# Layer-0 attention: relative products in 32x32 tiles, a quarter of the replicated queries, upper queries first

### What is the reference?

```python
q = (layernorm(x) @ Wq.T + bq)   # 16 heads of 8
k = (ctx @ Wk.T + bk)
v = (ctx @ Wv.T + bv)
QEr = einsum('bhsd,ld->bhsl', q, Er)
Srel = _skew(QEr)          # pad one column, reshape, drop one row
attn = softmax(where(causal, (q @ k.T + Srel) / sqrt(8), -inf))
x = x + attn @ v
x = x + moe0(layernorm(x))   # top 2 of 16 experts
x = x + decoder(layernorm(x), ctx)   # k2, v2 of its cross attention come from ctx
x = x + moe1(x)
```

### What does the change do?

A block of 16 queries is taken as 4 groups of 4. The score tile's partitions are now (group, head, query in the group). `rep_q` repeats a head's queries on 4 places instead of 16, within each quarter of 32 partitions; quarter g holds the queries of group g. A relative product, 128x128 before, becomes four on the 32x32 tiles of the array's diagonal. The masking passes are a quarter as wide, 64 columns a head. The lower pairs compute 128 keys, whatever their place. The pairs run 4 to 7 and then 0 to 3, and the residual and layer norm of the upper 128 tokens come between the last pairs. k and v of the cross attention are computed between pairs instead of behind them. ctx is turned in a bank of its own and copied by VectorE instead of ScalarE, ahead of the queries. Each k_stack load becomes three, one per copy, with 4 KB rows.

```diff
+QUAD = 4
+SHIFTS = BLK // QUAD
+HALF = PAIRS // 2
+PAIR_ORDER = (*range(HALF, PAIRS), *range(HALF))
+RELW = SEQ - BLK + P
...
-    rep = [("rep", b, h) for h in range(HEADS)]
-    return ([("load", b, None), ("stat", b, "X"), ("wide", b, 0), ("wide", b, 1), ("norm", b, ("X", None)),
-             ("wide", b, 2), ("wide", b, 3), ("turn", b, None), ("q0", b, None)] + rep[0:4] + [("ctx", b, None)] + rep[4:6]
-            + [("k0", b, None)] + rep[6:8] + [("v", b, 0), ("v_aug", b, 0)] + rep[8:]
-            + [("pair", b, s) for s in range(PAIRS + 3)]
-            + [("x1", b, "attention"), ("stat", b, "X1"), ("k", b, 2), ("v", b, 2), ("norm", b, ("X1", None)),
-               ("split", b, "k"), ("v_aug", b, 2), ("turn", b, None), ("base", b, "X1"), ("route", b, 0)]
+    pairs = [("pair", b, i) for i in range(PAIRS + 3)]
+    return ([("load", b, None), ("stat", b, "X"), ("wide", b, None), ("norm", b, ("X", None)), ("turn", b, None), ("ctx", b, None),
+             ("q0", b, None)] + [("rep", b, h) for h in range(HEADS)] + [("k0", b, None), ("v", b, 0), ("v_aug", b, 0)]
+            + pairs[0:2] + [("k", b, 2), ("split", b, "k")] + pairs[2:4] + [("v", b, 2), ("v_aug", b, 2)] + pairs[4:PAIRS]
+            + [("x1", 1, "attention")] + pairs[PAIRS:PAIRS + 1] + [("stat", 1, "X1")]
+            + pairs[PAIRS + 1:PAIRS + 2] + [("norm", 1, ("X1", None)), ("turn", 1, None)] + pairs[PAIRS + 2:]
+            + [("x1", 0, "attention"), ("stat", 0, "X1"), ("norm", 0, ("X1", None)), ("turn", 0, None), ("base", b, "X1"),
+               ("route", b, 0)]
...
-                              ap=[[0, PARTS], [n, PARTS * DH], [1, n // 2]])
-                load(k_stack[:, a - 1, HEADS // 2 * half:HEADS // 2 * (half + 1), :], src, k_stacked[a - 1][half])
+                              ap=[[n, PARTS * DH], [1, n // 2]])
+                for copy in range(PARTS):
+                    rows_ = slice(PARTS * DH * copy, PARTS * DH * (copy + 1))
+                    load(k_stack[rows_, a - 1, HEADS // 2 * half:HEADS // 2 * (half + 1), :].rearrange("p h t -> p (h t)"), src,
+                         k_stacked[a - 1][half])
...
-                bank_ = REP_BANKS[h // 2 % len(REP_BANKS)]
-                if h % 2 == 0:
+                bank_ = REP_BANKS[h // GROUP]
+                lo = BLOCKS * SHIFTS * (h % GROUP)
+                if h == 0:
+                    pe.wait_ge(wq_spread, 1)
+                if h % GROUP == 0:
                     free(bank_)
-                    pe.wait_ge(wq_spread, h // 4 + 1)
-                ins = pe.matmul(bank_[:, SEQ * (h % 2):SEQ * (h % 2 + 1)], wq_rep[:, h, :, :].rearrange("p r d -> p (r d)"),
-                                xT[:, :], start=True, stop=True)
-                if h % 2:
+                tokens = xT[:, :].rearrange("p (a g r) -> p a g r", g=QUAD, r=SHIFTS)
+                for g in range(QUAD):
+                    ins = pe.matmul(bank_[32 * g:32 * (g + 1), lo:lo + BLOCKS * SHIFTS],
+                                    wq_rep[:, h, :, :].rearrange("p r d -> p (r d)"), tokens[:, :, g, :], start=True, stop=True)
+                if h % GROUP == GROUP - 1:
                     ins.then_inc(rep_mm, 1)
                     read_by(bank_, (rep_ready, h + 1))
 
-            def pair(s, vs):
-
-                if s < PAIRS:
+            def pair(i, vs):
+
+                if i < PAIRS:
+                    s = PAIR_ORDER[i]
...
-                            pe.matmul(banks[hg][:, SEQ * pos:SEQ * pos + w], rep_q[:, a, P * hg:P * (hg + 1)], er_s[:, at:at + w],
-                                      start=pos == 0, stop=False)
+                            for g in range(QUAD):
+                                mine = slice(32 * g, 32 * (g + 1))
+                                pe.matmul(banks[hg][mine, SEQ * pos:SEQ * pos + w],
+                                          rep_q[mine, a, HG * hg:HG * (hg + 1), :].rearrange("p h r -> p (h r)"),
+                                          er_s[mine, at:at + w], start=pos == 0, stop=False)
                     for pos in range(2):
-                        hi = SEQ * pos + w
-                        lo = hi - BLK * (2 - pos)
+                        lo, hi = SEQ * pos + BLK * (2 * s + pos), SEQ * pos + w
...
-                for k, head in enumerate((h - 1, h)):
-                    t.done(v.scalar_tensor_tensor(out=rep_q[:, :, BLK * head:BLK * (head + 1)],
-                                                  in0=bank_[:, SEQ * k:SEQ * (k + 1)].rearrange("p (a r) -> p a r", r=BLK),
-                                                  scalar=col[:, COL_BQR + head:COL_BQR + head + 1], in1=mine,
-                                                  op0=ALU.add, op1=ALU.mult), rep_ready)
-
-            def pair(s):
-
-                if s < PAIRS:
-                    w = pair_width(s)
+                if h % GROUP == 0:
+                    v.wait_ge(rep_mm, h // GROUP + 1)
+                lo = BLOCKS * SHIFTS * (h % GROUP)
+                mine = col[:, COL_ROW:COL_ROW + SHIFTS].unsqueeze(1).to_broadcast([P, BLOCKS, SHIFTS])
+                t.done(v.scalar_tensor_tensor(out=rep_q[:, :, h, :],
+                                              in0=REP_BANKS[h // GROUP][:, lo:lo + BLOCKS * SHIFTS].rearrange("p (a r) -> p a r", r=SHIFTS),
+                                              scalar=col[:, COL_BQR + h:COL_BQR + h + 1], in1=mine,
+                                              op0=ALU.add, op1=ALU.mult), rep_ready)
...
-            return 2 * BLK * (s + 1)
-
-        def pair_slot(s, hg, pos):
-            return 4 * (s % 2) + 2 * hg + pos
-
-        def pair_turns(s):
-
-            return [(s, 0, 0)] if s < PAIRS // 2 else [(2 * s - PAIRS // 2, 1, 0), (2 * s - PAIRS // 2 + 1, 2, 1)]
-
-        def pair_turns_before(s):
-            return s if s < PAIRS // 2 else 2 * s - PAIRS // 2
+            return P if s < HALF else 2 * BLK * (s + 1)
+
+        def pair_slot(i, hg, pos):
+            return 4 * (i % 2) + 2 * hg + pos
+
+        def pair_turns(i):
+
+            return [(2 * i, 1, 0), (2 * i + 1, 2, 1)] if i < HALF else [(i + HALF, 0, 0)]
+
+        def pair_turns_before(i):
+            return 2 * i if i < HALF else i + HALF
+
+        def pair_tile(q):
+
+            return 1 - q // 2
...
+            def widen():
+
+                v.wait_ge(wq_in, 16)
+                once = wa_s[:, W_Q[0], :].rearrange("p (h d) -> p h d", d=DH)
+                t.done(v.tensor_copy(wq_rep[:, :, :, :], once.unsqueeze(2).to_broadcast([P, HEADS, SHIFTS, DH])), wq_spread)
...
+            def take_ctx():
+                v.wait_ge(ctx_turned, 1)
+                t.done(v.tensor_copy(ctxT[:, :], CTX_BANK[:, 0:SEQ]), ctx_read)
```

More of the change, by code:

```diff
@@ L196, in number @@
 def number(merged):
-    counter = {"ctx": "turns", "turn": "turns", "turn_a": "turns", "m0": "m0 of", "m1": "m1 of"}
+    counter = {"turn": "turns", "turn_a": "turns", "m0": "m0 of", "m1": "m1 of"}
     n, run, first, out = defaultdict(int), {}, {}, []
@@ L227, in __call__ @@
     def __call__(self, kind, b):
-        return max(self.of[kind, b], self.of[kind, ALL])
+        return max(self.of[kind, k] for k in ((*range(TILES), ALL) if b == ALL else (b, ALL)))
 TURNS = [
@@ L264, in build @@
         er_s = sb("er_s", [P, RELW])
-        own_q = sb("own_q", [P, BLOCKS, HG, BLK])
+        own_q = sb("own_q", [P, BLOCKS, QUAD, HG, SHIFTS])
         k_nat = sb("k_nat", [P, SEQ])
         idt_b = sb("idt_b", [P, P], BF16)
-        causal = sb("causal", [P, 2 * BLK], BF16)
+        causal = sb("causal", [P, P], BF16)
         pT0 = sb("pT0", [P, 3, 8, SEQ])
@@ L650, in own_queries @@
                 act.wait_ge(q_nat_mm, 1)
+                tokens = Y[:, 0:SEQ].rearrange("p (a g r) -> p a g r", g=QUAD, r=SHIFTS)
                 for k in range(HG):
-                    t.done(act.activation(own_q[:, :, k, :], Y[:, 0:SEQ].rearrange("p (a r) -> p a r", r=BLK), ACT.Identity,
+                    t.done(act.activation(own_q[:, :, :, k, :], tokens, ACT.Identity,
                                           bias=col[:, COL_BQH + k:COL_BQH + k + 1], scale=col[:, COL_OWN + k:COL_OWN + k + 1]),
@@ L654, in own_queries, with pair @@
                            own_ready)
-            def pair(s):
-                if s < PAIRS:
-                    if s == 0:
+            def pair(i):
+                if i < PAIRS:
+                    if i == 0:
                         act.wait_ge(p0_clear, 1)
-                    if s >= 2:
-                        act.wait_ge(pair_turned, pair_turns_before(s - 1))
-                    w = pair_width(s)
+                    if i >= 2:
+                        act.wait_ge(pair_turned, pair_turns_before(i - 1))
+                    w = pair_width(PAIR_ORDER[i])
@@ L669, in pair @@
                                                   bias=nmax0[:, k:k + 1]), pair_exped)
-                if 1 <= s <= PAIRS:
-                    for e, plane, _ in pair_turns(s - 1):
+                if 1 <= i <= PAIRS:
```

(92 more changed lines are left out.)

54 lines of the change are left out of this document (22 added, 32 removed).

### What did one profiled run look like?

One profiled execution on the slowest core, in us unless ns is written; L12 is line 12 of the kernel. 1 busy time (PEld: TensorE's weight loads), 2 busy tenths in 40 slices (PEclk: granted clock), 3 DMA queues, 4 the chain that ended last, 5 costly groups with the idle time before them and its releaser, 6 DMA issues.

```text
span 197.6 us, 3828 instructions; the slowest of 8 cores (194.8 to 197.6 us)
## 1 busy us (share of the span) xinstructions
PE 155.8 (79%) x1356; PEld 130.4 (66%) x1356; DVE 114.5 (58%) x407; ACT 96.2 (49%) x254; POOL 37.1 (19%) x51
## 2 busy tenths in 40 slices
PE   0798999997649999999395359988876976678765
PEld 0576998885538889999274257766754754667654
DVE  3278121643166155263489446995796876788573
ACT  3350333554233774520135528974896972338640
POOL 2799500000010000000990000000000000102342
PEclk9999658999785899999759958999999999589999
DMA  6999995000001110000002410000120000000000
GB/s 104 233 310 330 309 327 225 9 0 5 0 0 40 56 67 0 3 0 0 0 13 66 110 79 18 3 0 20 27 50 32 3 0 3 0 0 3 16 2 13
DMA packets 7071, 12.24 MB, mean 62 GB/s; under 512 B 2236, under 2 KB 4956, under 8 KB 6924
## 3 DMA queue, kind: packets, MB, share of 16 engines
q1 hardware_dynamic: 6764, 11.86, 20.5%
q10 hardware_dynamic: 288, 0.14, 0.2%
HBM read 11.07 MB, written 0.92 MB: 61 GB/s over the span
## 4 chain that ended last, share of the span: by engine, by line
PE 54%; DVE 18%; ACT 11%; DMA 10%; issue 6%; SPq 0%; POOL 0%; DVEq 0%; ACTq 0%
PE bank L1072 8%; PE bank L1084 7%; DMA q_half<-q_dram 6%; PE bank L895 6%; PE bank L905 4%; PE bank L919 4%; ACT soft L700 4%; PE bank L989 3%; PE bank L1112 3%; PE bank L977 2%; PE bank L1005 2%; ACT own_q L652 2%; DVE soft L1343 2%; PE bank L823 2%; DVE hid L1302 2%
## 5 line engine op out<-in xcount | busy, mean ns | idle before, releaser
L700 ACT ACTIVATE soft<-soft,nmax 128x256 f32<-128x256 f32 x64 | 28.2, 499 | 14.6 <-DVE nmax L1343 14.4
L1343 DVE CUSTOM_DVE_ANT_0 soft<-bank,mbias 128x256 f32<-128x256 f32 x64 | 24.0, 419 | 10.8 <-PE bank L977 10.7
L989 PE MATMUL bank<-idt,soft 128*128 128x128 f32 x128 | 21.0, 291 | 1.0 <-ACT soft L700 0.8
L668 ACT ACTIVATE soft<-bank,nmax 128x32 f32<-128x32 f32 (+7 forms) x32 | 9.5, 381 | 24.5 <-DVE nmax L1315 18.3
L989 PEld LDWEIGHTS bank<-idt,soft 128*128 128x128 f32 x128 | 15.8, 149 | 4.4 <-ACT soft L700 3.0
L1072 PE MATMUL bank<-xT,w_s 128*128 128x256 f32 x64 | 17.3, 428 | 0.0
L1315 DVE TENSOR_REDUCE nmax<-bank 128x2 f32<-128x64 f32 (+7 forms) x16 | 6.6, 453 | 18.4 <-PE bank L905 18.4
L823 PE MATMUL bank<-idt,ns 128*128 128x128 f32 x12 | 4.0, 383 | 15.1 <-DVE ns L1235 13.6
L422 POOL TENSOR_SCALAR w_s<-k_full,col 128x256 f32<-128x256 f32 x10 | 9.1, 930 | 34.9 <-PE bank L1084 34.9
L1072 PEld LDWEIGHTS bank<-xT,w_s 128*128 128x128 f32 x64 | 13.6, 220 | 2.2
L977 PE MATMUL bank<-k_stack,q_half 72*128 72x256 bf16 x44 | 8.9, 293 | 7.5 <-DMA q_half<-q_dram 6.7
(11 more groups left out here) (177 smaller groups left out, 333.7 us busy)
## 6 DMA issues: line engine op xcount, KB each, us to landing
w_s<-w_in SPq DMA_DIRECT2D x8, 512.0 KB, 12.1
wm_s<-wm_in SPq DMA_DIRECT2D x1, 1728.0 KB, 20.0
k_stack<-k_dram SPq DMA_DIRECT2D x4, 288.0 KB
row<-rows_in SPq DMA_DIRECT2D x1, 640.0 KB, 10.7
q_half<-q_dram SPq DMA_DIRECT2D x2, 288.0 KB
wf_s<-wf_in SPq DMA_DIRECT2D x1, 512.0 KB, 19.5
wa_s<-wa_in SPq DMA_DIRECT2D x1, 384.0 KB, 15.9
k_dram<-k_parts SPq DMA_DIRECT2D x6, 64.0 KB
```

What stands on the lines that cost most here:

```text
L668: t.done(act.activation(p0_s[:, k, 0:w], PAIR_BANKS[s % 2][hg][:, SEQ * pos:SEQ * pos + w], ACT.Exp, bias=nmax0[:, k:k + 1]), pair_exped)
L700: t.done(act.activation(p_s[:, m % 3, lo:hi], sc_s[:, m % 3, lo:hi], ACT.Exp, bias=nmax[:, m % HEADS, j:j + 1], scale=-1.0), exped)
L989: ins = pe.transpose(bank_[:, to:to + P], p_s[:, e % 3, lo:lo + P], idt[:, :])
L1343: t.done(v.tensor_tensor_reduce(sc_s[:, m % 3, lo:hi], score_bank(m)[:, lo:hi], add, -SCALE, BIG, ALU.add, ALU.min, nmax[:, m % HEADS, j:j ...
```

### How fast was the old version?

| | before |
| --- | --- |
| time, median of 3 (lowest to highest) | 199.44 us (198.79 to 200.54) |
| the profiled execution: time, span | 199.38 us, 197.6 us (cores 194.8 to 197.6) |
| busy: PE, PEld, DVE, ACT, POOL | 155.8, 130.4, 114.5, 96.2, 37.1 us |
| chain that ended last: PE, DVE, ACT, DMA | 54%, 18%, 11%, 10% |
| granted TensorE clock, cores | 0.896 to 0.913 of 2.4 GHz |
| q_half<-q_dram in the chain | 6% |

### Faster or slower?

Faster: a run takes 6.5% less time than it did.

| | before | after |
| --- | --- | --- |
| ratio, 95% interval | 1 | 0.9347 (0.9233 to 0.9462) |
| time by that ratio | 199.24 us | 186.2 us |
| the profiled execution: time, span | 199.38, 197.6 us | 187.44, 185.6 us (cores 181.0 to 185.6) |
| PE, PEld, DVE, ACT busy | 155.8, 130.4, 114.5, 96.2 us | 148.1, 118.9, 111.0, 96.9 us |
| q_half<-q_dram in the chain | 6% | 2% |

The kernel is 13.0 us faster (199.24 times 0.0653), 9.0 us were forecast; 186.2 us lies 0.3 us under the range. Behind the ratio stand two executions of the kernel after, 185.43 and 187.44 us, and its interval reaches from 184.0 to 188.5 us; so the time may lie on either side of the range's end, but the sum of 190.4 us lies 1.9 to 6.4 us above it.

A forecast was written before the change was run, and what follows sets the result against it. The prediction took preparation, pairs and tail before the router, then a mixture bound by TensorE's own work, so the gain carries. Sum: 199.4 - 5.5 - 3.5 = 190.4 us, range 186.5 to 195.5.

The forecast's parts named there:

- the split k_stack loads: Stacked-key loads, each split in three: said to add issues and surely shorten none, put at 0.
- Start of the pairs: Preparation before the pairs, ending at 18.98 us: narrower masking passes and VectorE turning ctx start pairs near 13.5, 5.5 us gained.
- The pairs: Attention stretch until about 47 us: tiles overlap, saved weight loads set against wider key products and softmax, 0 in all.
- the feared case: Relative products: the four diagonal tiles stream one after another, 12 us takes three times more on top, near 225 us; slower 0.05.
- The tail: Last scores to router, 12 us: fewer value products and turns, one tile to normalise, keys and values gone earlier; 3.5 us gained.
- The clock: Stretches of lower granted clock may fall elsewhere; this widened the range and had no term in the sum.

### Why the direction was right and the size was not

The kernel became 13.0 us faster (ratio 0.9347, 0.9233 to 0.9462); 9.0 us were forecast. Of the 12.0 us between the profiled spans, 197.6 and 185.6 us: 6.7 us ahead of the end of the layer-0 mixture, 5.3 us where layer 1 begins. The forecast had all 9.0 us in the attention, where 6.6 were gained, and none in layer 1, where 5.3 were: two errors of opposite sign, and that the total came within 4.2 us is in part luck.

**The step that failed: the split k_stack loads were put at 0. They are the largest single cause.** Before, TensorE stood from 110.3 to 115.7 us, 5.4 us, until the stacked keys (k_stack) and queries (q_half) had landed, and the tail of these loads ran at 0.18 to 0.19 of the DMA engines, 75 GB/s: 3 of 16. The split alone, made in the kernel before, gave a ratio of 0.9736 (0.964 to 0.9833), 5.3 us. The kernel after with its loads whole again took 193.15 us against 187.44, 5.7 us more. Splitting them into three by heads, each with its three copies still outermost, took 192.97 us, though TensorE's stand fell from 5.45 to 3.56 us: what removes the stand is the 24 rows as outermost dimension, not the number of loads. That agrees with the Trainium skill, "DMA: Bandwidth & Descriptors", the section on why a DMA increments its semaphore by 16: a copy is carried by the largest number up to 16 that divides the slowest dimension on both sides, 3 before and 12 after by that rule. The trace agrees: behind one early record a whole load has three landings, a split one twelve, and the DMA share rose from 0.19 to between 0.59 and 0.79. The profile page of the kernel before had the clue: q_half<-q_dram was 6% of the chain, 12 us, a row for which the forecast had no term. The load named there was not the slow one by itself: nine of its twelve parts had landed by 112.90 us, and the last three came at 115.25 to 115.61 us, right behind the three parts of k_stack (114.86 to 115.22). Behind the stand TensorE's clock was at 0.50 for another 4 us.

**Start of the pairs: 5.5 us forecast, 4.6 measured** (18.98 to 14.38). The masking passes fell from 0.43 to 0.198 us each, even below the estimated 0.25; 0.6 us went to x, which landed later in that execution. The start carries through to the router: with every masking pass made twice the pairs began 2.7 us later and the router 2.9. The whole kernel took 6.0 to 6.8 us longer; nearly half of that came in layer 1, unexplained.

**The pairs: 0 forecast, 0 measured, but from two things that cancel.** From their start to the last scores it is 28.2 us in both. That the relative products in four 32x32 tiles of the array's diagonal overlap, as forecast, is shown: 1.93 us over 256 columns where full products took 1.89. So the feared case, tiles one after another and 225 us, did not come. But before, the granted clock was 0.50 from 20.9 to 31.2 us on the slowest core (6.8 us long on five of the cores, 10.2 on three), with TensorE busy throughout; after, it was 1.00. An estimate of what that cost: 3 to 4.5 us, since the same four transposes took 1.05 us in it and 0.59 behind it, and relative products over 64 columns 1.67 us in it, over 160 columns 1.28 behind it. About as much work was added in the chain: the causal products went from 0.7 to 1.7 us, the value products inside the stretch from 1.1 to 2.0, the keys and values of the second layer's cross attention took 1.1, and TensorE stood 0.8 us in two waits. The relative products of the four lower pairs, now 128 columns wide, took 4.2 us against 6.1, mostly at half clock, before.

**The tail: 3.5 us forecast, 2.0 measured** (12.04 to 10.05). The forecast counted one tile to normalise; the other's norm stands in the chain too, since its turn comes ahead of the last transposes on TensorE and uses their bank. Its steps fill 2.2 us of the chain, but the input of these transposes was ready at 47.24 us and they began at 48.08, so it cost 0.8 of the 1.5 us that were missing; the rest is not accounted for. Most of what was gained comes from the order: with the lower pairs first, everything else kept, the tail was 11.7 us, the router started 2.3 us later and the ratio was 0.9437 (0.9399 to 0.9476).

**The clock: the forecast gave it no term and left it to the range, and what lowered it before stays open.** TensorE stood only 0.97 us ahead of the pairs of the kernel before, yet the clock fell to 0.50 in them on all eight cores, also with the split loads alone. Full 128x128 products added beside the repeated projections left it at 1.00 through the pairs on all cores; products over all rows in the pairs, on seven of eight. A pause of 4 us ahead of the pairs lowered it, and six full products in that pause kept it up on seven cores and won 1.3 us back (ratio 0.962 against 0.9687, intervals that overlap). The latter agrees with the Trainium skill, "TensorE: Matmul & The Clock Gate", "What's actually happening", where the clock follows how busy the engine has been. The DMA engines were fully busy around these pairs both before and after (shares of 0.9 to 1.1), so they alone do not lower it either. Not tried: the whole 128x128 relative products with their narrow first pairs, which this change removed and no run put back.

### What carries over to other kernels?

Look at the DMA share while an engine stands for a load: here a share of 3/16 said that the outermost dimension of the access pattern, three copies, kept the load on three engines, and one load per copy with its rows outermost set it free. When a wait is named after one transfer, see which others run beside it: here the last parts of the named one landed right behind those of a load on three engines. A chain shows which steps ended last, not what one of them costs: look when the other input of the next step was ready. A step that is meant to hide in a tail has to come behind the critical steps on every in-order engine and bank that it shares with them.

### What did the runs show that was not expected?

- 3.2 us of added passes cost 2.9 us up to the router, with the clock at 0.50 after TensorE's 4 us pause, and 6.0 us in all; what took the rest is not known. Products that nobody reads, put into the pause, won back 1.3 us.
- With full products added beside the projections TensorE worked at about half speed until 23.5 us on the slowest core (1.15 against 0.63 us for the same two instructions), and until 9 to 15 us on the others, at a granted clock shown as 1.00.
- Four 32x32 tiles of the diagonal, writing the four quarters of one PSUM bank, cost over 160, 192, 224 and 256 columns 1.22, 1.43, 1.65 and 1.86 us in the chain for a pair's 16 tile products; its four full products cost 1.28, 1.30, 1.71 and 1.73.
